# An attention block with a 4-bit feed-forward on one core: unit order, place of the second norm and the bias

## The chip, the cores and the metric

One NeuronCore of a Trainium2 chip runs the whole kernel. The metric is the device time of one execution in microseconds, as the median of several runs. Times inside an execution come from the hardware profiler's trace and are counted from the first instruction.

## The reference

`x` is 1 x 1024 x 256. Six vectors of 256 (`sa, ca, ga, sb, cb, gb`) come from `silu(c) @ wmod`; `ga` and `gb` keep their sign and are pushed to a magnitude of at least 0.25. All arithmetic is float32.

```python
h = layernorm(x) * (1 + ca) + sa
kv_latent = h @ W_to_kv.T                 # 64
c  = kv_latent @ W_compress.T             # 32
ch = layernorm(c) * ln_gamma + ln_beta
q = ch @ W_q_comp.T ; k, v = split(ch @ W_kv_comp.T)
q, k = rope(q), rope(k)
p = softmax(causal(q @ k.T / sqrt(32)))   # 1024 x 1024, one head
z = (p @ v) @ W_comp2lat.T                # 64
x = x + ga * (z @ W_to_kv + z @ W_out_res.T + b_out_res)
h = layernorm(x) * (1 + cb) + sb
inter = gelu(h @ Wg.T) * (h @ Wu.T)       # 1024 x 2048
x = x + gb * (inter @ Wd.T)
```

`Wg`, `Wu` and `Wd` arrive as 4-bit codes with a scale per block of 32 and are decoded in the kernel.

## The kernel before, in words

The 1024 tokens are worked in two halves of 512 (`h` = 0, 1), each of four tiles of 128 (`HT`). Every engine has its program written out by hand in one order, and semaphores join the programs; nothing reorders them, so the order on an engine is a queue.

Attention of a half: statistics and norm on VectorE (`stats1`, `norm1`), the power of -0.5 on GpSimd (`rsqrt`), transposes (`transpose1`), projection to `c` (`project_c`), its norm (`compress`, `normc`), transposes, query, key and value (`project_qkv`), the rotation (`rotate`, `stack_qk`, `split_qk`), scores for the row maxima only (`scores`, `row_max`, turned over into the queries by `max_rows`), then for each block of 128 keys the scores again with the keys on the partitions (`key_scores`), exponentials on ScalarE (`exps`: each block once in full and once rounded, the rounded one as high part), the low part by subtraction (`probs_low`: on VectorE for even blocks of the second half, on GpSimd for odd ones), and three value products (`attend`). The first half has 4 blocks, the second 8. A ring of three buffers holds the exponentials. Then `out_high` and `out_stack` split the result in two, `output` multiplies with the output weights, `residual1` divides by the row sums and adds to `xres`, and `stats2`, `norm2`, `transpose2`, `stage_h0`/`full_h0`/`h_low` make the input of the feed-forward, as a high and a low part.

The operands of the big matmuls have the type fp32r; each is held as a high part (the value rounded to it) and a low part (what is left), and a product is three matmuls. `decode` makes one of 8 groups of weights on VectorE in four steps, `split_high` copies its high part on ScalarE, `weights_low` subtracts for the low part, in two halves: on GpSimd for groups 0 and 1, on VectorE for the others (among the steps of `decode_more`).

The feed-forward runs in 32 units: half `h`, group `g`, part `e`. `gate_up(n)` makes gate and up in two PSUM banks (12 matmuls of 512 columns), `gelu` goes to SBUF on ScalarE, `inter_full` multiplies by up on VectorE, `inter_hi` and `inter_low` split it, and `down(n)` adds 12 matmuls of 256 columns to the sums in banks 2 and 3. Before, the 16 units of half 0 come first, then the 16 of half 1; `down` lags two units. Half 1 uses the same two banks for its sums, after half 0's are read (`scale_out`, `ys_ready`). Unit 0's gate and up stand among the last key blocks of half 1's attention; half 0's second norm stands behind the row maxima of half 1 on VectorE.

The bias: `gab = ga * b_out` is made on VectorE (L757), and GpSimd adds it to all eight tiles of `xres` ahead of the residual (`add_bias`, L475 to L482). The bias comes by a transfer of its own that repeats it over 128 partitions (L332).

`stay_warm` issues matmuls on zeros whose result is not used. A matmul has one line in the trace (L832); transposes have L857, L896 and L978.

## Time and profile before

| | us |
|---|---|
| median of 3 runs | 220.42 (218.98 to 221.61) |
| the profiled execution | 219.04 |
| its span, first to last instruction | 217.2 |
| TensorE busy | 196.9 |
| VectorE busy | 133.4 |
| ScalarE busy | 73.6 |
| GpSimd busy | 30.0 |

The profiled execution lasts 1.84 us longer than its span. PE is TensorE, PEld its weight loads, DVE VectorE, ACT ScalarE, POOL GpSimd. Matmuls overlap in the trace, so the mean duration of one is longer than their distance. "Idle before" in brackets is the time the engine stood idle ahead of a row, with what released it.

### The profile page before, as it was taken

To read this page: it belongs to the slowest core of one execution; us is meant where nothing else is said; L and a number is where in the kernel's file an instruction comes from. 1 tells how busy PE (TensorE), PEld (TensorE's weight loads), DVE (VectorE), ACT (ScalarE), POOL (GpSimd) and SP (SyncE) were. 2 spreads that over 40 slices of the span, in tenths; PEclk is the share of its full clock that TensorE was granted. 3 is DMA by queue.
4 is the path that set the end of the run, shared out by engine and by line. 5 is a ranking of instruction groups with operands and counts; after the bars stand their busy time and mean duration, and the time that the engine had idled before them with its cause. 6 is when DMAs were issued, how large, how long until landed. Compare 5 with 4: busy or idle time off the path is not lost. (4 is left out here: it accounts for less than half of the span.)

```text
span 217.2 us, 2912 instructions
## 1 busy us (share of the span) xinstructions
PE 196.9 (91%) x1061; PEld 157.3 (72%) x1064; DVE 133.4 (61%) x267; ACT 73.6 (34%) x119; POOL 30.0 (14%) x36
## 2 busy tenths in 40 slices
PE   7799898799587887999999998989999999999991
PEld 2494595565365775888888886868788888888891
DVE  1677946768699397978878966246632333323235
ACT  2010403241467654253352522633223322332320
POOL 4412506324151710000000010000000000000000
PEclk9997965599999999999999999999999999999999
DMA  5996551000000000000000000000200000000002
GB/s 190 313 302 169 194 194 68 0 3 0 0 0 0 2 3 0 0 2 0 3 0 0 3 0 0 0 0 3 98 0 0 3 0 0 0 3 0 0 0 97
DMA packets 5644, 8.95 MB, mean 41 GB/s; under 512 B 544, under 2 KB 3776, under 8 KB 5632
## 3 DMA queue, kind: packets, MB, share of 16 engines
q1 hardware_dynamic: 5216, 8.46, 12.2%
q10 hardware_dynamic: 416, 0.33, 0.6%
q8 instruction: 8, 0.13, 0.3%
q14 instruction: 4, 0.03, 0.0%
HBM read 7.73 MB, written 1.05 MB: 40 GB/s over the span
## 5 line engine op out<-in xcount | busy, mean ns | idle before, releaser
L832 PE MATMUL ps<-H,WH 128*128 128x512 f32 x256 | 76.4, 398 | 5.9 <-DVE wmod_sb L694 2.5
L832 PEld LDWEIGHTS ps<-H,WH 128*128 128x128 f32 x256 | 45.2, 188 | 16.9 <-DVE wmod_sb L694 4.3
L832 PE MATMUL ps<-WH,IS 128*128 128x256 f32 x256 | 45.6, 281 | 0.2 <-DVE wmod_sb L704 0.2
L414 ACT ACTIVATE IS<-wmod_sb 128x512 fp32r<-128x512 f32 x32 | 20.2, 632 | 70.2 <-PE ps L832 36.7
L832 PEld LDWEIGHTS ps<-WH,IS 128*128 128x128 f32 x256 | 38.7, 188 | 2.9 <-issue 0.6
L832 PE MATMUL ps<-H,WL 128*128 128x512 f32 x128 | 40.3, 396 | 0.0
L297 DVE TENSOR_TENSOR IS<-wmod_sb,IS 128x512 fp32r<-128x512 f32 x32 | 22.1, 691 | 29.5 <-ACT IS L414 25.6
L694 DVE TENSOR_TENSOR wmod_sb<-ps,wmod_sb 128x512 f32<-128x512 f32 x32 | 22.1, 690 | 29.5 <-PE ps L832 23.5
L832 PEld LDWEIGHTS ps<-H,WL 128*128 128x128 f32 x128 | 24.0, 188 | 5.9
L832 PE MATMUL ps<-WL,IS 128*128 128x256 f32 x128 | 25.6, 281 | 0.0
L408 ACT ACTIVATE wmod_sb<-ps 128x512 f32<-128x512 f32 x32 | 19.0, 593 | 16.3 <-PE ps L832 16.2
L832 PEld LDWEIGHTS ps<-WL,IS 128*128 128x128 f32 x128 | 19.7, 190 | 0.0
L473 POOL TENSOR_TENSOR rstd<-var,power 128x4 f32<-128x4 f32 x6 | 6.3, 1056 | 72.5 <-DVE var L525 64.9
L670 DVE SCALAR_TENSOR_TENSOR W<-codes,W 128x1536 f32<-128x1536 fp8e4 x8 | 15.7, 1957 | 0.2
L832 PE MATMUL ps<-idle 128*128 128x512 bf16 x43 | 13.8, 460 | 1.9 <-POOL idle L459 1.3
L402 ACT ACTIVATE WH<-W 128x1536 fp32r<-128x1536 f32 x8 | 11.9, 1484 | 1.0 <-DVE W L670 1.0
L832 PE MATMUL ps<-PH,VS 128*128 128x512 f32 (+3 forms) x24 | 8.9, 401 | 3.6 <-DVE PL L271 3.0
L251 DVE TENSOR_TENSOR WL<-W,WH 128x768 fp32r<-128x768 f32 x12 | 10.9, 950 | 0.0
L832 PEld LDWEIGHTS ps<-idle 128*128 128x128 bf16 x46 | 5.0, 116 | 8.0 <-issue 4.6
L832 PEld LDWEIGHTS ps<-PH,VS 128*128 128x128 f32 x24 | 4.8, 206 | 5.2 <-ACT PH L371 4.8
L518 DVE BATCH_NORM_STATS2 stats<-xres 128x6 f32<-128x256 f32 x16 | 5.6, 414 | 4.8 <-DMA xres<-x 4.8
L481 POOL TENSOR_TENSOR xres<-xres,gab 128x256 f32<-128x256 f32 x8 | 7.6, 975 | 6.2 <-DVE gab L757 6.2
(116 smaller groups left out, 191.4 us busy)
## 6 DMA issues: line engine op xcount, KB each, us to landing
W<-scales SPq DMA_DIRECT2D x8, 384.0 KB
xres<-x SPq DMA_DIRECT2D x2, 512.0 KB, 6.2
wmod_sb<-wmod SPq DMA_DIRECT2D x1, 1024.0 KB, 10.4
out<-xres SPq DMA_DIRECT2D x4, 256.0 KB, 2.2
W<-packed SPq DMA_DIRECT2D x8, 96.0 KB
wmod_sb<-wmod SPq DMA_DIRECT2D x1, 512.0 KB, 7.3
rope_sb<-rope SPq DMA_DIRECT2D x1, 512.0 KB, 11.9
cst<-consts SPq DMA_DIRECT2D x1, 322.0 KB, 4.8
```

The lines of the kernel that those rows point to most:

```text
L251: engine.tensor_tensor(WL[:, g, e, :], W[:, g, e, :], high(g)[:, e, :].bitcast(F32), ALU.subtract).then_inc(done, 1)
L297: engine.tensor_tensor(IS[:, b, 1, :], inter[:, b, :], IS[:, b, 0, :].bitcast(F32), ALU.subtract).then_inc(i_lo, 1)
L402: act.activation(high(g), W[:, g], ACT.Copy).then_inc(w_hi, 1)
L408: act.activation(gel[:, b, :], bank(unit_banks(n)[0]), ACT.Gelu_apprx_tanh).then_inc(gelu_done, 1)
L414: act.activation(IS[:, b, 0, :], inter[:, b, :], ACT.Copy).then_inc(i_hi, 1)
L473: pool.tensor_tensor(rstd[:, k, :], var[:, k, :], power[:], ALU.pow).then_inc(rstd_ready[k], 1)
L481: last = pool.tensor_tensor(xt, xt, gab[:], ALU.add)
L518: dve.bn_stats(stats[:, i, :], xres[:, i, :]).then_inc(chain, 1)
L670: dve.scalar_tensor_tensor(W[:, g], vals, FP8_BIAS, W[:, g, 1, :].unsqueeze(1).to_broadcast([P, 2, WORDS]), ALU.mult, ALU.mult).then_inc(d ...
L694: dve.tensor_tensor(inter[:, b, :], bank(unit_banks(n)[1]), gel[:, b, :], ALU.mult).then_inc(inter_done, 1)
L832: return pe.matmul(o, lhsT, rhs, start=start, stop=stop)
```

## The change

- **First half's norm.** On VectorE, `stats2(0)`, `norm2(0)`, `full_h0` and `h_low(0)` follow half 0's attention output at once, ahead of half 1's query split and row maxima. On TensorE, `transpose2(0)` stands ahead of `stack_qk(1)`.
- **Units 0 to 2.** `gate_up(0)`, `(1)` and `(2)` stand between and behind the two parts of half 1's `scores`; unit 3 and the downs 0 to 2 stand among its key blocks. On ScalarE three gelus precede half 1's exponentials, and the others follow them.
- **Order of the units.** Ten units of half 0, then pairs of units of half 1 and half 0 in turn, then half 1's last. Half 1's sums have banks 6 and 7. Half 1's norm stands at units 6 and 7, its transposes at unit 8. The loops on VectorE and ScalarE over the last units are written out.
- **Weights.** GpSimd makes the low parts of groups 0 to 4 (one half of group 1 goes to VectorE), in between half 1's odd probability blocks.
- **Bias.** A 65th row of the output weights holds the bias, and the constant part of the row sums brings it in; `add_bias`, `gab` and the transfer are gone. The residual takes one reciprocal for four tiles.
- **First half's attention.** On VectorE the row maxima precede the output weights' split; on TensorE half 1's `project_c` is cut in two around `max_rows(0)`, and the 16 one-column products of `mod_columns` move behind the third key score.

```diff
-EARLY = 3
-H0_BLOCK = 4
-H1_UNIT = 14
+MIXED = 5
+EARLY = 4
+ORDER = [(0, g) for g in range(MIXED)]
+for _g in range(MIXED, GROUPS):
+    ORDER += [(1, _g - MIXED), (0, _g)]
+ORDER += [(1, _g) for _g in range(GROUPS - MIXED, GROUPS)]
+UNIT = [(h, g, e) for h, g in ORDER for e in range(2)]
+H1_UNIT = FIRST[1] - 2
+HIGH_AT = {5: 4, 10: 5, 14: 6, 18: 7}
...
-        GATE, UP, Y = 0, 1, 2
+        GATE, UP, Y = 0, 1, (2, 6)
...
-            act.dma_start(bout_sb[:], b_out.unsqueeze(0).to_broadcast([P, D])).then_inc(bout_in, 16)
...
             out_high(0)
+            split_high(0)
             v_high(1)
-            split_high(0)
+            gate_b_row()
+            stage_h0()
             qk_high(1)
-            act.wait_ge(gb_done, 1)
-            act.activation(gb_b[:], bank(3, D), ACT.Copy).then_inc(gb_out, 1)
+            gelu(0, 0, False)
+            split_high(1)
+            inter_hi(0, 0, False)
+            gelu(1, 1, False)
+            inter_hi(1, 1, False)
+            gelu(2, 0)
             max_rows(1)
-            exps(1, 0, H0_BLOCK)
-            stage_h0()
-            exps(1, H0_BLOCK, 2 * HT - 1)
-            split_high(1)
-            exps(1, 2 * HT - 1, 2 * HT)
+            exps(1, 0, 2)
+            inter_hi(2, 0)
+            exps(1, 2, 4)
             split_high(2)
...
+            exps(1, 4, 2 * HT)
+            gelu(3, 1)
+            out_high(1)
+            inter_hi(3, 1)
+            split_high(3)
+            for n in range(4, ALL):
...
-            add_bias(0)
             rsqrt(N_LNC + 1)
-            add_bias(1)
-            weights_low(pool, 0, range(2), w_lo_pool)
+            weights_low(pool, 0, (0,), w_lo_pool)
             rsqrt(N_LN2)
-            for b in range(1, 2 * HT, 2):
-                probs_low(pool, 1, b, b + 1)
-            weights_low(pool, 1, range(2), w_lo_pool)
+            weights_low(pool, 0, (1,), w_lo_pool)
+            weights_low(pool, 1, (0,), w_lo_pool)
+            probs_low(pool, 1, 1, 2)
+            probs_low(pool, 1, 3, 4)
+            weights_low(pool, 2, (0,), w_lo_pool)
+            probs_low(pool, 1, 5, 6)
+            weights_low(pool, 2, (1,), w_lo_pool)
+            probs_low(pool, 1, 7, 8)
+            weights_low(pool, 3, range(2), w_lo_pool)
+            weights_low(pool, 4, range(2), w_lo_pool)
             rsqrt(N_LN2 + 1)
...
             split_v(0)
             split_qk(0)
+            row_max(0, 0, HT)
             dve.wait_ge(wo_done, 1)
...
-            row_max(0, 0, HT)
+            decode(0, 3)
+            probs_low(dve, 0, 0, 1)
+            compress(1)
+            probs_low(dve, 0, 1, HT)
+            normc(1)
...
+            decode(1, 0, 3)
+            out_stack(0)
             gamma_beta(1)
...
+            residual1(0, range(HT))
+            stats2(0)
             rotate(1)
             split_v(1)
-            residual1(0, range(HT - 1))
-            split_qk(1)
-            residual1(0, (HT - 1,))
-            row_max(1, 0, len(pieces(1)))
-            stats2(0)
-            probs_low(dve, 1, 0, 1)
             norm2(0, range(HT))
...
             full_h0()
             h_low(0, (0, 1))
+            split_qk(1)
+            decode(1, 3)
+            inter_full(0, 0, False)
+            row_max(1, 0, 4)
+            weights_low(dve, 1, (1,), w_lo)
+            inter_low(dve, 0, 0, False)
+            inter_full(1, 1, False)
+            row_max(1, 4, len(pieces(1)))
+            inter_low(dve, 1, 1, False)
+            decode(2, 0, 3)
+            inter_full(2, 0)
+            decode(2, 3)
+            probs_low(dve, 1, 0, 1)
+            inter_low(dve, 2, 0)
+            probs_low(dve, 1, 2, 3)
+            decode(3)
             probs_low(dve, 1, 4, 5)
-            decode(2, 0, 2)
             probs_low(dve, 1, 6, 7)
...
             scores(0, 0, HT)
+            project_c(1, 0, 2)
+            max_rows(0)
+            project_c(1, 2, HT)
+            key_scores(0, 0, 0)
+            key_scores(0, 1, 1)
+            key_scores(0, 2, 2)
             for m, vec in ((M_SB, SB), (M_CB, CB)):
                 last = mod_columns(bank(GA_B)[:, D + m:D + m + KT], vec, True)
...
             attend(0, 3, 3)
+            transpose_c(1)
+            output(0)
             project_qkv(1)
-            output(0)
-            stay_warm(6, 3)
-            stack_qk(1)
-            stay_warm(4, 10)
-            scores(1, 0, len(pieces(1)))
             pe.wait_ge(x1_ready, HT)
             products(bank(3, D), [(silu[:, k:k + 1].to_broadcast([P, P]), wmod_sb[:, k, GB * D:(GB + 1) * D])
                                   for k in range(KT)]).then_inc(gb_done, 1)
+            stay_warm(6, 8)
+            transpose2(0)
+            stack_qk(1)
+            gate_up(0, later=False)
+            scores(1, 0, 4)
+            pe.wait_ge(gb_out, 1)
+            gate_up(1, later=False)
+            scores(1, 4, len(pieces(1)))
+            gate_up(2, after_own_banks=True)
             max_rows(1)
-            stay_warm(4, 4)
+            down(0)
             for b, k in blocks(1):
                 key_scores(1, b, k)
-                if b == 2 * HT - 2:
-                    gate_up(0, first=True, later=False)
+                if b == 2:
+                    gate_up(3)
+                elif b in (4, 6):
+                    down(b // 2 - 1)
                 if b >= 2:
                     attend(1, b - 2, k - 2)
-                if b == H0_BLOCK - 1:
-                    transpose2(0)
...
+    attn64[DLAT, A_KV:A_KV + D] = a["L0_attn_b_out_res"]
+    attn64[DLAT, A_LAT + QK:A_LAT + QK + DC // 2] = 4 / DC
+    attn64[DLAT, A_LAT + QK + DC // 2:A_LAT + P] = 2 / DC
```

## Rows read from the trace of the kernel before

**Rows 1.** The page, second part: granted clock in 40 equal slices, in tenths.

```profile
PEclk9997965599999999999999999999999999999999
```

**Rows 2.** Stretches: length, busy time and count of each engine, clock, DMA share, GB/s.

```profile
28.97:42.50 13.53, 11.24 (x45) 8.76 (x46) 8.16 (x17) 3.45 (x9) 5.78 (x5) 0.50 0.21 80
43.90:67.15 23.25, 18.50 (x88) 11.34 (x90) 19.50 (x41) 10.26 (x18) 7.48 (x5) 1.00 0.00 1
67.15:84.60 17.45, 14.51 (x72) 11.61 (x72) 13.81 (x21) 10.16 (x18) 5.74 (x4) 1.00 0.01 1
85.00:119.00 34.00, 34.00 (x194) 29.03 (x193) 27.78 (x39) 14.88 (x21) 0.00 (x0) 1.00 0.00 1
...
153.20:211.90 58.70, 58.70 (x344) 51.61 (x345) 20.48 (x33) 16.63 (x27) 0.00 (x0) 1.00 0.03 10
211.90:217.20 5.30, 0.66 (x6) 0.46 (x4) 2.75 (x8) 0.00 (x0) 0.00 (x0) 0.95 0.29 99
...
15.40:18.70 3.30, 3.08 (x8) 1.61 (x9) 2.63 (x9) 0.00 (x0) 2.18 (x2) 0.50 0.76 149
```

**Rows 3.** Timeline of TensorE, half 0's attention: start, length, operation, count, idle before.

```profile
27.32 2.19 PE L832 MATMUL ps<-silu,wmod_sb 128*128 128x1 f32 x16
29.38 3.60 PE L832 MATMUL ps<-wcm,xnT 128*128 128x32 f32 x16
32.91 1.92 PE L832 MATMUL ps<-cst,nmax 128*32 128x128 f32 x8
35.51 0.79 PE L832 MATMUL ps<-QS,KS 128*128 128x512 f32 x1 [0.68 <-ACT QS L359]
...
39.58 0.76 PE L832 MATMUL ps<-PH,VS 128*128 128x512 f32 x1 [1.39 <-DVE PL L271]
```

**Rows 4.** Timeline of TensorE, half 1's attention and the first unit.

```profile
60.09 0.47 PE L832 MATMUL ps<-PH,VS 128*128 128x512 f32 x1 [1.58 <-DVE PL L271]
...
67.15 0.73 PE L832 MATMUL ps<-H,WH 128*128 128x512 f32 x2 [1.20 <-ACT H L386]
```

**Rows 5.** Timeline of VectorE, gate times up of two neighbouring units.

```profile
204.11 0.69 DVE L694 TENSOR_TENSOR wmod_sb<-ps,wmod_sb 128x512 f32<-128x512 f32 x1 [1.33 <-PE ps L832]
...
208.33 0.69 DVE L694 TENSOR_TENSOR wmod_sb<-ps,wmod_sb 128x512 f32<-128x512 f32 x1 [1.33 <-PE ps L832]
```

**Rows 6.** Timeline of VectorE: output weights, maxima, residual, statistics, two decode steps, norm.

```profile
26.04 0.41 DVE L761 TENSOR_TENSOR wo<-ps,ga_b 128x256 f32<-128x256 f32 x1
...
27.50 1.68 DVE L608 TENSOR_REDUCE nmax<-ps 128x1 f32<-128x128 f32 x4
...
50.98 0.48 DVE L626 SCALAR_TENSOR_TENSOR xres<-ps,rden,xres 128x256 f32<-128x256 f32 x1
...
55.65 1.40 DVE L518 BATCH_NORM_STATS2 stats<-xres 128x6 f32<-128x256 f32 x4
...
69.14 1.06 DVE L662 TENSOR_SCALAR fields<-W 128x384 int32<-128x384 int32 x1
...
78.40 0.36 DVE L662 TENSOR_SCALAR fields<-W 128x384 int32<-128x384 int32 x1
...
130.51 1.38 DVE L553 TENSOR_SCALAR xn<-xres,mv,rstd 128x256 f32<-128x256 f32 x4 [1.13 <-POOL rstd L473]
```

**Rows 7.** Timeline of GpSimd: low weights of a group, the power, a probability block.

```profile
47.73 3.58 POOL L251 TENSOR_TENSOR WL<-W,WH 128x768 fp32r<-128x768 f32 x2 [7.71 <-ACT WH L402]
57.74 1.02 POOL L473 TENSOR_TENSOR rstd<-var,power 128x4 f32<-128x4 f32 x1 [6.43 <-DVE var L525]
...
68.96 1.02 POOL L271 TENSOR_TENSOR PL<-PF,PH 128x384 fp32r<-128x384 f32 x1 [5.01 <-ACT PH L371]
```

**Rows 8.** Timeline of ScalarE: attention output's copy, a weight copy, a table load.

```profile
43.92 0.60 ACT L377 ACTIVATE o_hi<-ps 128x512 fp32r<-128x512 f32 x1 [2.00 <-PE ps L832]
...
72.83 1.49 ACT L402 ACTIVATE WH<-W 128x1536 fp32r<-128x1536 f32 x1 [0.99 <-DVE W L670]
74.34 1.28 ACT L408 ACT_TABLE_LOAD   x1
```

More of the change, by code:

```diff
@@ L29 @@
 DLAT, DC = 64, 32
+ROWS = DLAT + 1
 FF = 2048
@@ L473, in rsqrt @@
                 pool.tensor_tensor(rstd[:, k, :], var[:, k, :], power[:], ALU.pow).then_inc(rstd_ready[k], 1)
-            def add_bias(h):
-                pool.wait_ge(gab_ready, 1)
-                pool.wait_ge(x1n_ready, HT * (h + 1))
-                for j in range(HT):
-                    xt = xres[:, HT * h + j, :]
-                    last = pool.tensor_tensor(xt, xt, gab[:], ALU.add)
-                last.then_inc(xres_ready, 1)
             pool.wait_ge(a64_in, 16)
@@ L822, in _ @@
-            for n in range(2 * UNITS - 2, 2 * UNITS):
-                inter_full(n, n % 2)
-                inter_low(dve, n, n % 2)
+                elif n == LAST[0] + 2:
+                    scale_out(0)
+                    for j in range(HT):
+                        residual2(0, j)
+                decode_more(middle, steps_before(n + 1))
             scale_out(1)
@@ L1008, in down @@
             def down(n):
-                h, g, e = n // UNITS, n // 2 % GROUPS, n % 2
-                first, last = n % UNITS == 0, n % UNITS == UNITS - 1
+                h, g, e = UNIT[n]
+                first, last = n == FIRST[h], n == LAST[h]
                 pe.wait_ge(i_hi, n + 1)
@@ L1091, in _ @@
                     transpose2(1)
-                down(n - 2)
-            for d in (2 * UNITS - 2, 2 * UNITS - 1):
-                down(d)
+                if n > 4:
+                    down(n - 2)
+            down(ALL - 2)
+            down(ALL - 1)
 def kernel(**inputs):
```

190 lines of the change are left out of this document (86 added, 104 removed).

## The prediction

> **What bounds the kernel now.** I read the page's row of clock and busy slices first: only between some 27 and 43 us does TensorE's granted clock stay at its lower level of 1.2 GHz, apart from a short fall at 15 us [rows 1]. A table by stage comes next [rows 2]. The stretches of 85 to 119 and of 153.2 to 211.9 us have TensorE busy for all of their 34.00 and 58.70 us; the second part of the kernel is therefore a plain stream of matmuls, and the reader should see there that no other engine matters. One unit (gate, up and down of one half of the tokens with one eighth-half of the weights) comes every 4.22 us, the distance of two neighbouring products of gate and up on VectorE [rows 5]; about 2.8 us of it are gate and up (twelve products of 512 columns) and 1.4 us down (twelve of 256). 32 units make 135.0 us, which the change doesn't touch. What can be won is (a) the time before the first unit starts, 67.15 us [rows 4], (b) TensorE's idle time after that, and (c) nothing at the end: the last matmul ends near 212.56, so 4.64 us of tail follow [rows 2]. In the 23.25 us between the end of the first half's attention (43.9) and the first unit, TensorE has 4.75 us idle and warm-up matmuls in part of the rest. The timelines [rows 3, 4, 6 to 8] give the chain before that.
>
> So I write the time as a sum: T, the end of the first half's attention products, + B, from there to the first unit, + C, from the first unit to the last matmul, + the tail 4.64 + the 1.84 us by which the profiled execution (219.04) exceeds its span (217.2). Before: 43.9 + 23.25 + 145.4 + 4.64 + 1.84 = 219.0.
>
> **T, first half's attention.** Two things move. The row maxima now follow the scores at once; before, three operations on the output weights stood ahead of them from 26.04 to 27.50, and the maxima took 1.68 us [rows 6]. The scores come from 26.2 on, so the maxima end near 28.4 instead of 29.2. More important, TensorE's turn-over of the maxima stood behind 16 one-column products (27.32, 2.19 us) and the second half's projection (29.38, 3.60 us), and began only at 32.91 [rows 3]. Now half a projection stands ahead of it, which ends before 28.4. If the clock falls where it fell before, the turn-over (1.92 us at the low clock, about half at the high one) ends near 29.9, the other half projection (1.8 us) near 31.7, and the first key score starts there instead of at 35.51. But the 16 one-column products now stand between the third key score (ends near 33.4) and the first value product; the 2.19 us before lay mostly at full clock (the fall was at 28.97), and I take 3.7 us at the low one. So the first value product starts at 37.1 instead of 39.58 [rows 3], and what follows is the same chain (last key score, exponential, low part, three blocks): T = 43.9 - 2.5 = 41.4. The low parts aren't later than that: VectorE's last decode step of group 0 (under 2.3 us) starts at 29.8 and the first block's low part is ready near 34.5. Bounds: with the clock high throughout, all these pieces halve and the exponentials take over: T about 36.5; with the low clock a stage longer, 42.4.
>
> The bias costs no more than it gives: the 8 additions on GpSimd go (no wait on VectorE is behind them), one 128 KB transfer goes, and the output matmul has the same columns with 65 rows for 64. A shape of 65 rows could land later or earlier by a few tenths; I take 0 with bounds of -0.3 and +0.7, as the whole start waits for it.
>
> **B, to the first unit.** Before, half 1's scores, maxima and four exponentials stood in between. Now the chain is: copy of the output 0.60 [rows 8], its low part an estimated 0.75 (a residual addition of half the columns took 0.48, [rows 6]), four output products some 0.7, one reciprocal and four such additions 2.1, statistics 2.0 (1.40 and some 0.6 for the rest, [rows 6]), the power on GpSimd 1.02 [rows 7], which VectorE fills with the rotation and the value split: about T + 7.3. The norm (1.38 us for four tiles where GpSimd is idle, [rows 6]) then starts just after GpSimd has begun the other half of group 0's low weights, 1.79 us for one half (3.58 for two, [rows 7]). What happens to such a pair is in the trace: a VectorE operation of 0.36 us took 1.06 at 69.14 and ended just after the GpSimd subtraction that ran from 68.96 to 69.98 [rows 6, 7]: it was blocked until that one ended. So I take 1.38 + 1.79 = 3.2 for the norm, bounds 1.4 and 3.2: T + 10.4. The Trainium skill says it more sharply (SBUF — State Buffer, Who interferes with whom): whichever of the two engines has begun holds the shared pair of ports for its whole instruction. By that rule the norm would take 3.2 us in every run.
>
> At the lower bound of the norm the sum is 1.8 us smaller. The last transposes, and beside TensorE's stacking of queries and keys the two activations that make half 0's input, take an estimated 1.9, as an activation of that size took 0.6 [rows 8] and VectorE's part lies between the two: the first unit starts at T + 12.3, so B = 12.3 against 23.25.
>
> **C, the rest of TensorE's work.** From the first unit on there are 32 units (135.0) and the second half's attention. Its scores and key scores have 3,328 columns each and the value products three times that, 16,640 together; at 0.234 us per 512 (a unit's rate) 7.6 us, with 0.5 for masks, 1.0 for the maxima, 0.7 for the output and 0.8 for transposes: 10.6 us. To this come stalls, which I walked with the same durations, counting from the first unit: unit 2 waits for group 1's weights, since VectorE decodes it only after the query split, ScalarE copies it, and GpSimd takes 1.8 us over one half: 1.1 us; the maxima's turn-over waits for VectorE's second four reductions: 0.9; the last value block waits for GpSimd, which makes weights between two probability blocks: 0.9; unit 4 waits for the table load and unit 3's activation: 0.7; the second half's transposes 0.3; and GpSimd's blocking of VectorE through decode, 0.7. Together 4.6. C = 135.0 + 10.6 + 4.6 = 150.2. Bounds of the stalls are 0 (all covered) and 10, if every GpSimd subtraction between units 0 and 4 (10.5 us) blocked VectorE for its whole length and VectorE had no slack. Before, the stretch had stalls too, 2.94 us of them up to 84.6 [rows 2]; I take none of them as surviving by itself, since the list above replaces them. Mixing the halves costs nothing: VectorE then decodes a group in four units instead of two, and it kept up before (27.78 us busy in 34.0, [rows 2]). The second half's norm moves to units 6 and 7 and its transposes to unit 8, ahead of its first use in unit 10. The separate banks of the second half's sums take away a short wait of the second half's first sum on the first half's output. The tail doesn't change.
>
> Two table loads are added on ScalarE (gelu, exponential, gelu in place of one switch). A load took 1.28 us, and began 0.02 us after the copy before it had ended at 74.32 [rows 8]. The first new one fills ScalarE's wait for unit 0's gate, the second overlaps TensorE's down product; the last is the 0.7 us in the list. The Trainium skill speaks against this order (ScalarE: Activation LUTs, Table sets: the hidden batching unit): do all functions of one table set before switching; a switch costs about 2.66 us with its drain (What ACT_TABLE_LOAD costs). No drain shows in this row. By the page two more switches would add 5.3 us.
>
> By the row two loads add 2.6 at most.
>
> **The sum.** 41.4 + 12.3 + 150.2 + 4.64 + 1.84 = 210.4, 8.6 us under the profiled execution. That one lies 1.4 under the median of the three runs (220.42), so 1.4 up or down is the execution's own play; I set 210.0.
>
> **Rivals.** (1) The clock doesn't fall in the first half's attention, since the one-column and narrow products no longer stand in one row of 5.8 us: T = 36.5, time about 205.5. For it: the fall came within them. Against it: the scores just ahead of them are the same. (2) The clock falls again before the first unit. After the eight warm-up matmuls only transposes follow for some 3.2 us, while the longest gap that the trace has at full clock around the attention is 1.58 us [rows 4]. A fall like that of 15.4 to 18.7 us [rows 2] costs half its length, 1.7 us, and up to twice that: 212 to 213.5. (3) The table loads stand bare on the path: 1.9 us more than I counted, 212.3. (By the Trainium skill's price for a switch, named above, it would be 215.) (4) Slower: GpSimd's blocking becomes the bound. From the second part of group 0's weights to unit 4 GpSimd subtracts for some 12.3 us, and group 3 and 4's weights take 7.2 more. If each microsecond of it delays VectorE by 0.7 (0.70 us were lost beside one of 1.02, [rows 6, 7]) and VectorE has no slack, that is 13.7 us; less the 2.5 that I counted, 221.6. It decides once 8.6 us more of delay than I counted reach TensorE. Against it, much of VectorE's work there reads PSUM, and such an operation kept its 0.48 us at 50.98, beside the GpSimd subtractions of 47.73 to 51.31 [rows 6, 7]. (5) The first unit doesn't come earlier, as VectorE's one queue holds the norm back behind something I didn't see: 217 to 220.
>
> **Chances.** Forecast 0.36, (1) 0.20, (2) 0.20, (3) 0.11, (4) 0.06, (5) 0.07. The range from 204.5 to 215.5 takes in the first four with the bounds of T and of the stalls. A measurement here can tell about 1% (2.2 us) from no change. Faster by over 1%: 0.87; within 1%: 0.07; slower: 0.06.
>
> **What would show it.** In the profile after: the first key score of half 0 near 31.7 and its last value product near 41.4; the granted clock at its low level from about 29 to 39; the first gate matmul near 53.7; the norm stretched by a GpSimd subtraction; three table loads after the first one, one of them ahead of unit 3's gelu with TensorE waiting under 1 us; from unit 6 on no idle TensorE; the last matmul near 204 and a tail of 4.6 us. I am wrong in the main if the first gate matmul starts after 60, or if TensorE idles over 10 us between it and unit 6.

## The result, and the profile after

The changed kernel is faster: 213.36 us as the median of 4 executions (211.57 to 215.46) against 221.01 for the kernel before on the same chip; the ratio is 0.9597, 95% interval 0.95 to 0.9693. In a later series 7 executions had a median of 212.86 (210.81 to 216.36), ratio 0.9642 (0.9583 to 0.9701); the other kernels are compared with this series. Ratios are formed from the faster executions of both kernels, while the profiled one (215.46 us, span 213.7) is among the slower, at a mean granted clock of 0.943, so its times are compared with other executions only stage by stage.

The profiled execution by the terms of the sum (T is read up to 0.04 us behind the end of the last value product's row, in the same way for every run):

| | before | predicted | after | after - predicted |
|---|---|---|---|---|
| T, end of the first half's value products | 43.9 | 41.4 | 42.30 | +0.9 |
| B, to the first unit | 23.25 | 12.3 | 12.45 | +0.15 |
| C, to the last matmul | 145.4 | 150.2 | 154.29 | +4.1 |
| tail | 4.64 | 4.64 | 4.64 | 0 |
| outside the span | 1.84 | 1.84 | 1.78 | -0.1 |

The page's row of granted clock, in 40 slices (the counterpart of [rows 1]); each slice is 5.34 us:

```profile
PEclk9967975588999999999999999999999999999999
```

There are three falls: one between 11 and 21 us, a deep one between 27 and 43 us, within the first half's attention, and a shallower one between 43 and 53 us, ahead of the first unit. In finer windows the second runs from 29.0 to 42.7 us and the third from 46.1 to 49.5. Next the stretches of the changed kernel (counterpart of [rows 2]; columns: stretch, length, busy us and count of TensorE, of its weight loads, VectorE, ScalarE, GpSimd, then clock, DMA share and GB/s):

```profile
42.30:54.75 12.45, 10.89 (x42) 5.89 (x41) 10.89 (x25) 4.40 (x7) 4.59 (x3) 0.85 0.01 1
54.75:85.08 30.33, 26.45 (x141) 20.73 (x141) 26.57 (x34) 19.30 (x31) 13.28 (x7) 1.00 0.00 1
85.08:110.00 24.92, 23.16 (x127) 18.85 (x127) 18.89 (x37) 9.71 (x15) 9.08 (x5) 1.00 0.00 1
110.00:150.00 40.00, 40.00 (x228) 34.71 (x227) 24.64 (x36) 17.63 (x26) 0.00 (x0) 1.00 0.00 1
150.00:209.05 59.05, 59.04 (x348) 51.74 (x346) 25.56 (x45) 17.17 (x28) 0.00 (x0) 1.00 0.03 10
```

From 110 us on TensorE is never idle; the forecast had that from unit 6 on, in which it still waits 1.48 us (at 95.69, below). It is idle for 3.88 us in the stretch of the early units and for 1.76 in the next; both are stretches in which GpSimd is busy, and after them it does nothing more. The timeline of TensorE in the first half's attention (counterpart of [rows 3]):

```profile
26.43 0.33 PE L854 MATMUL ps<-KS,QS 96*128 96x128 f32 x1 [0.82 <-DVE KS L608]
...
28.65 1.58 PE L854 MATMUL ps<-cst,nmax 128*32 128x128 f32 x8
30.16 1.92 PE L854 MATMUL ps<-wcm,xnT 128*128 128x32 f32 x8
31.89 0.77 PE L854 MATMUL ps<-QS,KS 128*128 128x512 f32 x1
33.60 3.52 PE L854 MATMUL ps<-silu,wmod_sb 128*128 128x1 f32 x16
36.98 0.77 PE L854 MATMUL ps<-PH,VS 128*128 128x512 f32 x1
```

The turn-over begins at 28.65 instead of 32.91, the first key score at 31.89 (forecast 31.7), the first value product at 36.98 (37.1). TensorE before the first unit and, behind the "...", all its waits of 0.25 us or more after it (counterpart of [rows 4]):

```profile
48.39 2.45 PE L854 MATMUL ps<-idle 128*128 128x512 bf16 x8
51.58 1.41 PE L1001 MATMUL ps<-cst,xn 128*128 128x128 f32 x8 [0.74 <-DVE xn L562]
52.83 1.88 PE L854 MATMUL ps<-prod,cst 128*128 128x512 f32 x4
54.75 0.70 PE L854 MATMUL ps<-H,WH 128*128 128x512 f32 x2
...
63.93 0.71 PE L854 MATMUL ps<-H,WH 128*128 128x512 f32 x2 [0.99 <-issue]
67.49 1.06 PE L854 MATMUL ps<-cst,nmax 128*32 128x128 f32 x8 [0.52 <-DVE nmax L620]
81.47 0.48 PE L854 MATMUL ps<-PH,VS 128*128 128x512 f32 x1 [1.02 <-DVE PL L283]
84.71 0.30 PE L854 MATMUL ps<-PH,VS 128*128 128x128 f32 x1 [1.24 <-POOL PL L283]
95.69 0.73 PE L854 MATMUL ps<-H,WH 128*128 128x512 f32 x2 [1.48 <-DVE wmod_sb L713]
100.46 0.74 PE L854 MATMUL ps<-H,WH 128*128 128x512 f32 x2 [0.29 <-DVE wmod_sb L713]
```

The six sum to 5.54 us. The two that end with "DVE wmod_sb L713" are waits for VectorE's product of gate and up, which is kept in the memory of `wmod_sb` (as in [rows 5]); it stands behind decode steps in VectorE's queue, so these two are called the decode waits below. VectorE at the norm, at the first of the probability waits and at the long decode wait (counterpart of [rows 6]):

```profile
49.64 2.85 DVE L562 TENSOR_SCALAR xn<-xres,mv,rstd 128x256 f32<-128x256 f32 x4
...
76.33 2.74 DVE L681 SCALAR_TENSOR_TENSOR W<-codes,W 128x1536 f32<-128x1536 fp8e4 x1
79.00 3.46 DVE L283 TENSOR_TENSOR PL<-PF,PH 128x512 fp32r<-128x512 f32 x2
...
88.94 1.17 DVE L676 SCALAR_TENSOR_TENSOR codes<-W,fields 128x384 int32<-128x384 int32 x1
90.04 2.33 DVE L309 TENSOR_TENSOR IS<-wmod_sb,IS 128x512 fp32r<-128x512 f32 x1
...
93.29 1.75 DVE L681 SCALAR_TENSOR_TENSOR W<-codes,W 128x1536 f32<-128x1536 fp8e4 x1
94.95 0.68 DVE L713 TENSOR_TENSOR wmod_sb<-ps,wmod_sb 128x512 f32<-128x512 f32 x1
```

and GpSimd beside each of them (counterpart of [rows 7]):

```profile
49.58 1.80 POOL L263 TENSOR_TENSOR WL<-W,WH 128x768 fp32r<-128x768 f32 x1
...
77.42 3.35 POOL L263 TENSOR_TENSOR WL<-W,WH 128x768 fp32r<-128x768 f32 x1
...
87.84 3.98 POOL L263 TENSOR_TENSOR WL<-W,WH 128x768 fp32r<-128x768 f32 x2 [3.27 <-ACT WH L417]
```

The norm started 0.06 us behind a GpSimd subtraction and ended with 2.85 us where it needs 1.38 [rows 6]. A half group that took 1.80 us at 49.58 took 3.35 at 77.42: there the rows of both engines are longer. At the long decode wait the code step takes 1.17 us and the low part behind it 2.33, where the same operations take 0.56 (at 68.64) and 0.69 (at 101.16) while GpSimd is idle; that is 2.25 us more on VectorE's queue, ahead of the product that TensorE waits 1.48 us for. Of ScalarE's three later table loads (counterpart of [rows 8]) none has a wait of TensorE that ends with it; the wait of 1.24 us in which the third lies ends with GpSimd's probability block:

```profile
55.85 1.28 ACT L423 ACT_TABLE_LOAD   x1
69.19 1.28 ACT L381 ACT_TABLE_LOAD   x1
83.04 1.28 ACT L423 ACT_TABLE_LOAD   x1
```

### The profile page after: what moved, and what is told of

The parts are those of the page before. It is cut to its first block, busy times and chain, and to the rows that moved or that the text cites. A ratio compares the mean times of both kernels' runs of the same rounds, so it can differ in the third digit from the quotient of the medians.

```text
span 213.7 us, 2837 instructions
## 1 busy us (share of the span) xinstructions
PE 198.7 (93%) x1053; PEld 160.1 (75%) x1055; DVE 133.4 (62%) x255; ACT 76.3 (36%) x121; POOL 35.5 (17%) x33
## 4 chain that ended last, share of the span: by engine, by line
PE 50%; DVE 2%; DVEq 0%; issue 0%
PE ps L854 50%; DVE wmod_sb L723 1%; PE ps L1001 1%; DVE xres L730 0%; DVE wmod_sb L713 0%; DVE xres L637 0%; DVEq L88 0%
## 5 line engine op out<-in xcount | busy, mean ns | idle before, releaser
L854 PEld LDWEIGHTS ps<-H,WH 128*128 128x128 f32 x256 | 45.7, 188 | 13.8 <-DVE wmod_sb L713 2.6
L309 DVE TENSOR_TENSOR IS<-wmod_sb,IS 128x512 fp32r<-128x512 f32 x32 | 26.8, 839 | 33.4 <-ACT IS L429 30.1
L713 DVE TENSOR_TENSOR wmod_sb<-ps,wmod_sb 128x512 f32<-128x512 f32 x32 | 22.0, 687 | 22.6 <-PE ps L854 20.0
L263 POOL TENSOR_TENSOR WL<-W,WH 128x768 fp32r<-128x768 f32 x9 | 20.3, 2267 | 24.5 <-ACT WH L417 24.5
L681 DVE SCALAR_TENSOR_TENSOR W<-codes,W 128x1536 f32<-128x1536 fp8e4 x8 | 15.0, 1873 | 0.0
L854 PE MATMUL ps<-idle 128*128 128x512 bf16 x35 | 12.1, 494 | 1.8 <-POOL idle L473 1.3
L854 PE MATMUL ps<-PH,VS 128*128 128x512 f32 (+3 forms) x24 | 9.7, 432 | 2.3 <-POOL PL L283 1.2
L283 DVE TENSOR_TENSOR PL<-PF,PH 128x512 fp32r<-128x512 f32 (+3 forms) x8 | 6.7, 860 | 5.6 <-ACT PH L382 5.4
L854 PEld LDWEIGHTS ps<-idle 128*128 128x128 bf16 x37 | 4.5, 126 | 7.2 <-issue 4.6
L381 ACT ACTIVATE PF<-ps 128x512 f32<-128x512 f32 (+3 forms) x12 | 6.0, 497 | 9.3 <-PE ps L854 9.1
## 6 DMA issues: line engine op xcount, KB each, us to landing
rope_sb<-rope SPq DMA_DIRECT2D x1, 512.0 KB, 11.5
```

Of the source, the lines that this page charges most:

```text
L263: engine.tensor_tensor(WL[:, g, e, :], W[:, g, e, :], high(g)[:, e, :].bitcast(F32), ALU.subtract).then_inc(done, 1)
L283: engine.tensor_tensor(PL[:, k % RING, c0:], PF[:, k % RING, c0:], PH[:, k % RING, c0:].bitcast(F32), ALU.subtract).then_inc(low_maker(k)[ ...
L309: engine.tensor_tensor(IS[:, b, 1, :], inter[:, b, :], IS[:, b, 0, :].bitcast(F32), ALU.subtract).then_inc(i_lo, 1)
L381: act.activation(PF[:, k % RING, c0:], src, ACT.Exp, scale=SCALE).then_inc(p_full, 1)
L681: dve.scalar_tensor_tensor(W[:, g], vals, FP8_BIAS, W[:, g, 1, :].unsqueeze(1).to_broadcast([P, 2, WORDS]), ALU.mult, ALU.mult).then_inc(d ...
L713: dve.tensor_tensor(inter[:, b, :], bank(unit_banks(n)[1]), gel[:, b, :], ALU.mult).then_inc(inter_done, 1)
```

## The experiments

All ratios are to the kernel before, run beside them; the changed kernel has 0.9642 on that scale. The runs come from three series on three chips, and the changed kernel stands in the first of them only. T, B and C are the terms of the sum.

**after_again** is the changed kernel itself.

> The changed kernel once more, unaltered, as the yardstick for the others of this call. Its runs so far lie at 211.6 to 215.5 us, and the one that was profiled (215.46) has the first key score at 31.9, the first half's value products ending at 42.3 and the first unit at 54.75, with the granted clock low from 29.5 to some 42.6 and again from 46.5 to 49.7. Theory 1: the spread of 4 us is the length of the low clock in the first half's attention; then an execution near 211.5 ends that attention 2 to 4 us earlier and its stalls after the first unit are the same 8 us. Theory 2: the second fall of the clock makes the difference; then the attention ends at 42.3 again and the first unit comes 2 to 4 us earlier.

212.86 us, as above. Its profiled execution (216.36) has T 42.84, B 12.80 and C 154.30: C repeats to 0.01 us. Its seven executions mostly go with the mean granted clock: 216.36 us at 0.934, 215.03 at 0.941, 212.76 and 212.86 at 0.948, 213.10 at 0.955, 211.57 at 0.963, 210.81 at 0.971. As the profile fell on the slowest, it decides between neither theory. It does show something that the profile after does not:

```profile
49.33 3.62 PE L854 MATMUL ps<-idle 128*128 128x512 bf16 x8
52.74 1.13 PE L1001 MATMUL ps<-cst,xn 128*128 128x128 f32 x8
```

The warm-ups take 3.62 us instead of 2.45, and the transposes follow them without a wait for the norm, for which TensorE waited 0.74 us in the profile after. Here the warm-ups set B, not the norm.

**copy_units**: do the two added table loads cost anything in C? It leaves out the gelu of the first three units; activations of the same size stay in their place.

```diff
-    act.activation(gel[:, b, :], bank(unit_banks(n)[0]), ACT.Gelu_apprx_tanh).then_inc(gelu_done, 1)
+    act.activation(gel[:, b, :], bank(unit_banks(n)[0]), ACT.Copy if n < 3 else ACT.Gelu_apprx_tanh).then_inc(gelu_done, 1)
```

> Units 0 to 2 use a plain copy in place of gelu, of the same size, so two of the three later table loads of 1.28 us should go; the gelu of these three units is left out. Theory 1 (the forecast's): the first is hidden in ScalarE's wait for the gate, the second delays the first exponential by 0.5 us or less, while TensorE has unit 3 to do: 0 to 0.5 us faster. Rival (both loads on the path): 2 to 2.6 us faster by the duration in the rows. By the Trainium skill's price for a switch (ScalarE: Activation LUTs, What ACT_TABLE_LOAD costs) it would be 5.3.

Two of the three later table loads are gone, and C is 154.25, so they cost nothing that shows. The ratio is 0.9614 (0.9558 to 0.967), the same within the intervals. Its profiled execution (211.26) also shows the first half's attention without the low clock at the one-column products:

```profile
26.35 0.33 PE L854 MATMUL ps<-KS,QS 96*128 96x128 f32 x1 [0.82 <-DVE KS L608]
...
31.41 2.00 PE L854 MATMUL ps<-silu,wmod_sb 128*128 128x1 f32 x16
33.27 0.48 PE L854 MATMUL ps<-PH,VS 128*128 128x512 f32 x1
```

The first score starts 0.08 us from where it does after (26.43), the first value product 3.71 us earlier; T is 37.78.

**low2_vector**: group 2's low weights leave GpSimd.

```diff
@@ GpSimd @@
-            weights_low(pool, 2, (0,), w_lo_pool)
...
-            weights_low(pool, 2, (1,), w_lo_pool)
@@ VectorE @@
             probs_low(dve, 1, 6, 7)
+            weights_low(dve, 2, range(2), w_lo)
...
```

> Group 2's low weights move from GpSimd (two halves, 3.35 and 2.00 us in the profile, between its probability blocks) to VectorE (two halves of 0.95, behind its last probability block). Theory 1 (ports): GpSimd's subtraction of 77.4 to 80.8 blocked VectorE's two probability blocks, which took 3.46 us in place of 1.1, and made TensorE wait 1.02 at 81.47 and 1.24 at 84.71; both waits shrink to under 0.5 together, 1.5 to 2 us faster though VectorE has 1.9 us more to do. Rival (queue): VectorE was late because of its own work, the decode of group 3 ahead of these blocks; then the waits stay or grow by the added 1.9 us: 0 to 1.5 us slower.

C falls to 152.89, by 1.40; the ratio is 0.9572 (0.9509 to 0.9634), by itself not clear of the changed kernel's interval, so the reading rests on C. VectorE's rows there:

```profile
75.82 2.74 DVE L679 SCALAR_TENSOR_TENSOR W<-codes,W 128x1536 f32<-128x1536 fp8e4 x1
78.48 1.83 DVE L283 TENSOR_TENSOR PL<-PF,PH 128x512 fp32r<-128x512 f32 x2
80.23 1.81 DVE L263 TENSOR_TENSOR WL<-W,WH 128x768 fp32r<-128x768 f32 x2
```

The two probability blocks take 1.83 us instead of 3.46, TensorE's wait of 1.02 us is gone, its wait of 1.24 falls to 0.79 (together they were to fall under 0.5), and VectorE does the whole group in 1.81, for which GpSimd needed 3.35 + 2.00. The decode wait of 1.48 us stays: group 3 is still on GpSimd.

**low0_first**: the whole of group 0's low weights ahead of the power, so that none runs beside the norm.

```diff
-            weights_low(pool, 0, (0,), w_lo_pool)
+            weights_low(pool, 0, range(2), w_lo_pool)
             rsqrt(N_LN2)
-            weights_low(pool, 0, (1,), w_lo_pool)
```

> GpSimd makes both halves of group 0's low weights ahead of the power for the second norm, in place of one ahead of it and one behind it. In the profiles of the changed kernel the four norm tiles take 2.85 us, beside the subtraction of 1.80 us that GpSimd begins as soon as the power is done; the second half of the weights would fit into GpSimd's idle 2.44 us ahead of the power. Theory 1 (my term B: the norm is blocked by that subtraction): the norm takes 1.38 us again, the first unit stands 1.4 to 1.5 us nearer to the end of the first half's attention (10.9 in place of 12.4) and the time falls by as much, less what TensorE's warm-up matmuls then hold up. Rival (the norm is long for its strided output alone): 2.85 stays and nothing moves, or the power comes later by a few tenths.

The norm takes 1.38 us instead of 2.85, which shows that the subtraction stretched it. Yet B is 12.81 and the ratio 0.9661 (0.9594 to 0.9728). On TensorE:

```profile
46.31 3.62 PE L853 MATMUL ps<-idle 128*128 128x512 bf16 x8
49.72 1.36 PE L1000 MATMUL ps<-cst,xn 128*128 128x128 f32 x8
```

The norm ends at 48.76, the eight warm-up matmuls, at the low clock, only at 49.93; they are what the transposes wait for next, since TensorE's queue holds them ahead. The fair comparison is after_again, whose warm-ups took the same 3.62 us: B was 12.80 there, with the long norm. So in such an execution the norm's 2.85 us weren't what held the first unit.

**low0_warm3**: that, with `stay_warm(6, 3)` in place of `stay_warm(6, 8)`.

> The changed kernel with both halves of group 0's low weights on GpSimd ahead of the second norm's power, and with three warm-up matmuls for eight ahead of the first half's last transposes. Theory (in low0_first the norm took 1.38 us for 2.85, but eight warm-ups of 3.62 us at the low clock then held the transposes to 49.72, so nothing came of it): the transposes follow the norm, and the stretch from the last value product of the first half to the first unit shrinks from 12.8 to 11.3 us or less; the stretch after it stays 154.2; about 1.4 us less than the changed kernel, ratio near 0.957 to the kernel before. Rival (without warm-ups the clock stays at its lower level through transposes, stacking and into the first unit, as it did in mod_gap, where these took 1.97 and 2.76 us for 1.41 and 1.88): the stretch stays at 12.5 to 13.3 and the time at 0.964.

B falls to 11.65, as the theory has it in direction, but stacking takes 3.58 us, much of it at the low clock (1.88 after), as the rival has it. The ratio is 0.9639 (0.958 to 0.9697): a gain of 0.8 to 1.15 us in B can't be told from none here.

**combo2**: low0_warm3 and low2_vector together.

> The kernel of low0_warm3 with, as in low2_vector, group 2's low weights on VectorE behind its last probability block and not on GpSimd. Theory (the two savings lie in different stretches and add): the first unit as in low0_warm3, the stretch after it 152.8 as in low2_vector for 154.2, and the time near 0.950 of the kernel before. Rival (an earlier first unit meets weights, activations and probabilities that come no earlier, so the stretch after it grows by what was won ahead of it): the time as in low2_vector, 0.957.

Median 209.17 us (208.72 to 210.97), ratio 0.9485 (0.9441 to 0.9529). In the profiled execution B is 11.71 and C 153.05: both savings are there. Together they are 2.0 us against the profile after and 2.3 against after_again, while the ratios are some 3.5 us apart; where the rest comes from isn't shown. This is the fastest kernel of the study, faster than both given ones.

**combo234**: combo2 with groups 3 and 4 on VectorE too.

> The kernel of combo2 with the low weights of groups 3 and 4 on VectorE too (group 3's behind the second half's residual of unit 4, group 4's behind its norm's statistics); GpSimd then subtracts nothing for weights after group 1. Theory (the 1.48 us that TensorE waits at 95.69 in the changed kernel, for the decode of wmod on VectorE, are VectorE's blocking by GpSimd's 3.98 us of group 3): that wait goes, the stretch after the first unit is 151.3 to 151.8, and the time near 0.943 of the kernel before. Rival (VectorE has no time to spare there; two subtractions of some 0.94 us each for each group replace the blocking): the wait stays within 0.5 us of 1.48 or grows, and the time is that of combo2 or up to 2 us more.

TensorE's waits there:

```profile
87.39 0.70 PE L853 MATMUL ps<-H,WH 128*128 128x512 f32 x2 [0.48 <-issue]
89.61 0.73 PE L853 MATMUL ps<-H,WH 128*128 128x512 f32 x2 [0.58 <-DVE wmod_sb L708]
98.38 0.70 PE L853 MATMUL ps<-H,WH 128*128 128x512 f32 x2 [1.44 <-issue]
```

The decode wait of 1.46 us in combo2 shrinks to 0.58, so 0.88 of it was GpSimd's; but two waits come in that combo2 lacks: 0.48 us ahead of unit 6, whose low weights VectorE now makes, and 1.44 us ahead of unit 8, where VectorE's subtraction for group 4 runs from 96.45 to 98.27, up to that matmul. C is 153.54, the ratio 0.9523 (0.9472 to 0.9574), that of combo2 within the intervals. The rival's outcome: GpSimd's work on groups 3 and 4 is no pure loss, as VectorE has no free 1.8 us there.

**unmixed**: all 16 units of half 0 first, then half 1, with the places of the later weights adapted.

```diff
-MIXED = 5
+MIXED = 8
-HIGH_AT = {5: 4, 10: 5, 14: 6, 18: 7}
+HIGH_AT = {5: 4, 8: 5, 10: 6, 12: 7}
...
```

> The changed kernel with all 16 units of the first half ahead of the 16 of the second; the order of the first nine units, the separate sums of the second half and the place of its norm stay. VectorE then decodes a group in two units again in place of four, from group 5 on, and ScalarE copies its high part as often. Theory 1 (the forecast's): the mixing itself is worth nothing, within 0.7 us of the changed kernel, as the kernel before kept TensorE busy through such units (34.00 of 34.00 us). Rival (VectorE falls behind): the decode of groups 5 to 7 makes TensorE wait from unit 10 on, 2 to 5 us slower.

The ratio is 0.9819 (0.976 to 0.9878) and C 157.43: 3.1 us more. After 80 us TensorE has the last value block's and the two decode waits as above, and four that the changed kernel lacks, 2.64 us together:

```profile
106.43 0.74 PE L854 MATMUL ps<-H,WH 128*128 128x512 f32 x2 [0.97 <-DVE wmod_sb L713]
110.44 0.71 PE L854 MATMUL ps<-H,WH 128*128 128x512 f32 x2 [0.93 <-issue]
119.48 0.71 PE L854 MATMUL ps<-H,WH 128*128 128x512 f32 x2 [0.36 <-issue]
128.52 0.70 PE L854 MATMUL ps<-H,WH 128*128 128x512 f32 x2 [0.38 <-issue]
```

VectorE's decode and low weights are late; GpSimd does nothing beside it by then.

**bias_only**: the kernel before, with nothing changed but the bias (65th row; `add_bias`, `gab` and the transfer gone).

```diff
-            add_bias(0)
...
-            add_bias(1)
...
-                dve.wait_ge(xres_ready, h + 1)
+                dve.wait_ge(x1n_ready, HT * (h + 1))
```

> The kernel before with nothing but the bias as a 65th row of the output weights: the eight additions on GpSimd, the product with the gate on VectorE and the transfer over 128 partitions go. Forecast's reading: nothing waits for these, so within 0.5 us of the kernel before. Rival (ports): in the profile of before GpSimd's four additions for the second half (35.23 to 40.02) stand beside VectorE's last decode step (2.28 us against 1.75 alone) and the first low part (1.21 against 0.69), for which the first value product waits 1.39 us; without them the first half's attention ends about 1 us earlier and the time falls by 1.

Median 218.0, ratio 0.9891 (0.9853 to 0.9929). VectorE in the first half's attention, before and in this kernel:

```profile
35.29 0.81 DVE L570 TENSOR_TENSOR csq<-cc,rstd 128x128 f32<-128x128 f32 x1 [1.13 <-POOL rstd L473]
36.03 2.28 DVE L670 SCALAR_TENSOR_TENSOR W<-codes,W 128x1536 f32<-128x1536 fp8e4 x1
38.23 1.21 DVE L271 TENSOR_TENSOR PL<-PF,PH 128x512 fp32r<-128x512 f32 x1
```

```profile
36.58 0.29 DVE L557 TENSOR_TENSOR csq<-cc,rstd 128x128 f32<-128x128 f32 x1 [1.12 <-POOL rstd L470]
36.79 1.75 DVE L657 SCALAR_TENSOR_TENSOR W<-codes,W 128x1536 f32<-128x1536 fp8e4 x1
38.96 0.69 DVE L269 TENSOR_TENSOR PL<-PF,PH 128x512 fp32r<-128x512 f32 x1 [0.42 <-ACT PH L368]
```

Each is about 0.52 us shorter, and the first value product waits 0.30 us where it waited 1.39 [rows 3]. From the first key score to the first value product it is 3.00 us (36.80 to 39.80) for 4.07 before, 1.07 less. Before, GpSimd's second four additions stood beside them:

```profile
35.23 4.79 POOL L481 TENSOR_TENSOR xres<-xres,gab 128x256 f32<-128x256 f32 x4
```

**old_first_half**: the changed kernel with TensorE's old order.

```diff
             scores(0, 0, HT)
-            project_c(1, 0, 2)
+            pe.wait_ge(t1_ready, 2 * KT)
+            for m, vec in ((M_SB, SB), (M_CB, CB)):
+                last = mod_columns(bank(GA_B)[:, D + m:D + m + KT], vec, True)
+            last.then_inc(modb_done, 1)
+            project_c(1)
             max_rows(0)
-            project_c(1, 2, HT)
...
             key_scores(0, 2, 2)
-            for m, vec in ((M_SB, SB), (M_CB, CB)):
-                last = mod_columns(bank(GA_B)[:, D + m:D + m + KT], vec, True)
-            last.then_inc(modb_done, 1)
```

> The changed kernel with TensorE's old order in the first half's attention: the 16 one-column products of the modulation and the whole projection of the second half ahead of the maxima's turn-over. Theory (the sum's term for the first half: the first key score 3.8 us and the first value product 2.5 us earlier by the new order): the last value product ends 2 to 2.5 us later than in the changed kernel at like clock, some 44.5 us, and the rest is as it was; ratio 0.974 to 0.976. Rival (the length of the low clock sets when the first half ends, and the order only moves what lies in it): the end between 42 and 43 us and the time as after, 0.964.

217.94 us, ratio 0.9837 (0.9783 to 0.989): 2.0% slower than the changed kernel, more than expected. B (12.80) and C (154.34) are the same. Since the first score starts between 26.2 and 29.3 us in the executions below, the way from it to the end of the value products says more than T:

| | first score | one-column products | first value product | T | first score to T |
|---|---|---|---|---|---|
| before | 26.17 | 2.19 | 39.58 | 43.92 | 17.75 |
| bias_only | 28.56 | 1.99 | 39.80 | 44.12 | 15.56 |
| old_first_half | 29.27 | 2.00 | 39.61 | 44.82 | 15.55 |
| after | 26.43 | 3.52 | 36.98 | 42.30 | 15.87 |
| after_again | 26.70 | 3.52 | 37.52 | 42.84 | 16.14 |
| copy_units | 26.35 | 2.00 | 33.27 | 37.78 | 11.43 |
| combo2 | 28.36 | 1.99 | 35.27 | 39.79 | 11.43 |

With the products at 2.0 us, the new order takes 11.43, the old one 15.55. Part of that is the clock's: in copy_units and combo2 it falls 7.5 us after the first score (at 33.8 and 35.9), in old_first_half 5.0 us after it (at 34.3). Where it fell 2.6 us after the first score, as in the profile after (29.0), the new order took as long as the old one here. Of the other kernels with the new order low0_first, low0_warm3 and combo234 lie at 11.3 to 11.5 and low2_vector at 16.1; in unmixed, whose clock doesn't fall again between the first score and the first unit, it is 9.8. No run holds the clock in one place, so what the order gives at like clock stays open.

**mod_late**: the 16 one-column products behind half 0's output, their copies on VectorE behind its residual.

```diff
...
@@ TensorE @@
             output(0)
+            for m, vec in ((M_SB, SB), (M_CB, CB)):
+                last = mod_columns(bank(GA_B)[:, D + m:D + m + KT], vec, True)
+            last.then_inc(modb_done, 1)
             project_qkv(1)
```

> The 16 one-column products move from between the third key score and the first value product to behind the first half's output, and VectorE's two copies of their result behind the residual. In the profile of the changed kernel they take 3.52 us at the low clock while nothing else stands between 33.6 and 36.98. Theory 1 (they are on the path of T, as my sum has them): the first value product starts when the low part is ready, near 34.7, T falls by 2.3 to 3.5 us and the time by 2 to 3.5, if the value projection behind them doesn't become late (it would cost under 1). Rival: the last key block's exponential and low part, or a longer fall of the clock, take their place, and the time moves by less than 1 us.

T is 39.94 as hoped (13.4 us behind the first score, for 15.87 after), but B grows to 16.34; ratio 0.9748 (0.9674 to 0.9822). The second half's projection waits 0.41 us for the copies and starts at 45.07, the warm-ups behind it start at 50.46 and take 3.19 us (2.45 after), and the transposes come at 53.48.

**mod_gap**: the products in place of the eight warm-ups, their copies behind the norm.

```diff
...
@@ TensorE @@
-            stay_warm(6, 8)
+            for m, vec in ((M_SB, SB), (M_CB, CB)):
+                last = mod_columns(bank(6)[:, D + m:D + m + KT], vec, True)
+            last.then_inc(modb_done, 1)
             transpose2(0)
```

> The 16 one-column products take the place of the eight warm-up matmuls ahead of the first half's second transposes, in a PSUM bank that is free there, so that neither the value products nor the value projection wait for them; VectorE's two copies of their result follow the second norm. With the products behind the output, the attention ended 2.4 us earlier but the second projection and the warm-up matmuls at the low clock then held the transposes back by 3.9. Theory 1: both effects are as read, so here the attention ends 2.4 us (low clock) to 3 us earlier and the distance to the first unit stays near 12.4: 2 to 3 us faster. Rival (clock): without the warm-up matmuls the clock is low when the first units start, the stacking of queries and keys and unit 0 take up to twice their 4.5 us, and the gain is gone.

T 39.51, B 13.23, C 153.65, ratio 0.9631 (0.957 to 0.9691), no difference from the changed kernel. T is 11.27 us behind the first score, as in copy_units and combo2, which keep the products in their old place: where the clock stays up they are hardly on the path, and the first value product waits 1.52 us for VectorE's low part instead. At the lower clock the transposes take 1.97 us and stacking 2.76 (1.41 and 1.88 after), which uses up what the warm-ups' absence gives.

## Why the prediction held in its total and missed in parts

**The first unit comes about 12 us earlier: right in length, with a second holder that the chain left out.** B was 12.45 against 12.3, and the norm 2.85 us against 3.2, for the reason given: low0_first takes the subtraction away, and the norm falls to 1.38. By the Trainium skill's sharper rule (SBUF — State Buffer, Who interferes with whom) the engine that begins second is blocked for the whole of the other's instruction. The rows here agree in direction and nearly in size: the norm beside a subtraction of 1.80 us took 1.47 us longer than alone. What the prediction's chain didn't have is the warm-ups, which stand in TensorE's queue ahead of the transposes. TensorE waited for the norm where they were short (0.74 us in the profile after, 2.20 in unmixed, where they took 1.89); in after_again, copy_units, low2_vector and old_first_half they took 3.29 to 3.62 us and the transposes followed them directly, with B at 12.80. That B fits in both cases is partly luck: the two chains are nearly of one length.

**"Together 4.6": mis-sized.** This step failed by the most. C was 4.1 us above the forecast. The six waits sum to 5.54 us. Ahead of each the row of a pair of matmuls ends 0.16 us after the next could have begun (0.63 us for two at 0.47 a pair), so I estimate their cost at some 6.5. By name: unit 2's weights 0.99 (forecast 1.1), the maxima 0.52 (0.9), the last value block 1.24 (0.9), the table load none (0.7), the second half's transposes none (0.3); not foreseen were a second probability wait of 1.02, and 1.77 for GpSimd's hold on VectorE in decode where I had 0.7. low2_vector and combo234 show the cause: without the subtraction beside them, the first goes, and the longer decode wait (1.46 in combo2) shrinks to 0.58; what is left of it stands behind VectorE's own subtraction. Rival (4) was this mechanism at its full price, and it was priced too high. The 4.1 us divide up as follows, counted from each matmul's start to the next with the six waits taken out: the waits 5.54 (forecast 4.6), the second half's attention 11.5 (10.6), and the 768 matmuls of the 32 units 137.2 (135.0). Of the 2.2 us in the units, up to 1.0 are the 0.16 us ahead of each wait and 0.45 are in unit 0 (54.75 to 58.00 for the gate and up that take 2.8 otherwise); the rest isn't itemised.

**"The bias costs no more than it gives": wrong.** The step that failed is the term put at 0 with bounds of -0.3 and +0.7: the bias gives 1.1%, some 2.4 us. I had looked for a wait behind the eight additions; they stretched VectorE's work beside them, which is on the path of the first half's attention. This is the very mechanism that I applied to the norm. The rows account for 1.07 us of the 2.4 in this way. In these two profiles another 1.1 us between the first score and the first key score is the clock's, which fell at 28.95 before and at 32.5 in bias_only. The product with the gate (0.42 us on VectorE at 23.62) and the transfer went too and weren't tried by themselves, so the rest of the 2.4 stays open.

**"Mixing the halves costs nothing": true, but it gives.** Without it the time is 1.8% longer. Before, TensorE had no wait from 85 to 119 us [rows 2]; with units moved into the second half's attention, VectorE decodes later, and in unmixed it falls behind where a group's weights serve two units and not four. The sum B + C shows what that is worth: 168.65 before (168.52 in bias_only), 169.93 in unmixed, 166.74 after. Moving units forward without mixing, as arranged in unmixed, gains nothing from T on; the 10.8 us won in B come back in C (to which the second half's attention has moved). The early units undone by themselves were not tried.

**T: right mechanism, too small, and two levels.** The new order was to give 2.5 us. old_first_half shows about 4.3 (2.0%) over its executions, while single profiles show from nothing to 4.1, by where the clock falls. In the profiled execution after, the clock was low from 29.0 to 42.7 us (forecast 29 to 39), and T came within 0.9 us. In copy_units and combo2 the clock stayed up until the value products (T 37.78 in copy_units), and in unmixed it didn't fall there at all, which is the case of rival (1): 9.8 us from the first score, so 36.0 from a score at 26.2, for 36.5 by its working. That both levels occur in the same program is what the changed kernel's times from 210.81 to 216.36 us suggest by their clocks; only profiled executions could be seen inside, so for the changed kernel itself it is argued, not shown. Subtracting B + C and the rest (6.4) from the medians leaves, as an estimate, T near 45.3 before (220.4) and 39.7 after: 5.6 us of the gain lie before T and only 1.9 after it, where the forecast had 2.5 and 6.2. The runs point the same way: the bias (2.4) and the first half's order (4.3) together are 6.7 of the 7.9 us that 0.9642 makes of 220.4. So the total came out only 3 us off by luck: a gain before T that was put too small offset stalls that were put too small.

**Rivals.** (2), the clock's second fall before the first unit, was there (42.30 to 54.75 at 0.85), and it cost little: B is 12.50 in unmixed without it, 12.45 in the profile after and 12.80 in after_again, where it was longest. It becomes the price of removing the warm-ups, as mod_gap and low0_warm3 show. (3) is out: copy_units loses two of the table switches and gains nothing in C. By the Trainium skill's price of a switch (ScalarE: Activation LUTs, What ACT_TABLE_LOAD costs) the two would add 5.3 us, an estimate; the trace shows each load at 1.28 us, under TensorE's work, and the next activation 0.02 us behind it. (1) is the state of unmixed named under T, and in part that of copy_units and combo2; the time of 205.5 didn't come with it, as C was 4 us longer. (5) is out by B.

## What to carry to other kernels

When GpSimd shares a stretch with VectorE, ask of its every operation what it adds to VectorE's queue, also where nobody waits for GpSimd's result: taking out the bias additions, with their product and transfer, gave 1.1% here, and moving one group's subtraction to VectorE took 1.4 us off C. Moving two more groups gave nothing, as VectorE had no time free there. Work moved forward into a stretch takes time from the engines that used that stretch to prepare what comes next; ask whose slack it was, and give a prepared thing more uses (mixing) before counting the gain. And when a shortened step gives nothing, look in the waiting engine's own queue: here eight warm-up matmuls, whose result nobody uses, had become the wait.

## What the runs showed of the hardware that I had not expected

- One program on one core had execution times from 210.81 to 216.36 us, nearly in step with its mean granted clock (0.971 to 0.934). In the profiled executions of kernels with one order in the first half's attention the 16 one-column products took about 2.0 or 3.52 us, and that attention, from its first score on, 9.8, about 11.4 or 15.87 to 16.14.
- VectorE makes the low weights of a whole group in 1.81 us; GpSimd took 3.58 before [rows 7] and 3.35 + 2.00 beside VectorE's probability blocks and decode steps.
- Two table loads of 1.28 us each that began beside running matmuls cost TensorE nothing: C is 154.29 us with them and 154.25 without.
